# Counting graph edges in blocks of 16 destinations, with the degrees added on TensorE

### What does this kernel compute?

```python
loop = jnp.arange(n_nodes, dtype=edge_index.dtype)
row = jnp.concatenate([edge_index[0], loop])          # src
col = jnp.concatenate([edge_index[1], loop])          # dst
deg = jax.ops.segment_sum(jnp.ones_like(row, dtype=jnp.float32), row, num_segments=n_nodes)
dinv = jax.lax.rsqrt(deg)
norm = dinv[row] * dinv[col]
...
h = x @ W
msg = h[col] * norm[:, None]
out = jax.ops.segment_sum(msg, row, num_segments=n_nodes) + b
...
x = x + _L0_gnn_ref(_layernorm(x, axis=-1), edge_index, ...)
x = x + _L0_ffn_ref(_layernorm(x, axis=-1)[None], ...)[0]
```

### What does the change do?

Blocks hold 16 destinations in place of 32, so that there are 200 of them, eight to a tile of destinations, and the wide one-hot has 400 columns and one matmul. A loop pass handles one edge tile in place of four, and the number of passes is the exact number of tiles that reach the block. The one-hots lie in a ring of eight slots, whose slot is computed from a register (`c & 7`). PSUM holds four blocks in place of two. The adds on GpSimd are gone: TensorE multiplies each finished block's `counts` with the identity into a PSUM accumulator of 400 columns. The layernorm statistics of `x` move from before the loop to after it, and `x` from `AT` to `work`.

```diff
-WD = 32
+WD = 16
-GT = 4
-HT = 2
+RING = 8
+WBUF = 4
...
-            pool.wait_ge(win_out, WPT)
-            pool.tensor_copy(row_sums, counts[:, 0, :, :]).then_inc(summed, 1)
...
-                pool.tensor_tensor(row_sums, row_sums, counts[:, 1 - half, :, :], ALU.add).then_inc(summed, 1)
...
             dve.tensor_reduce(reach_1, reach, AX.X, ALU.max).then_inc(reach_set, 1)
-            dve.wait_ge(x_in, 32)
-            for tile in range(NT):
-                dve.bn_stats(stats[:, tile, :], x_all[:, tile, :]).then_inc(stats_set, 1)
...
                     with dve.Fori(0, n):
                         c = dve.snap(slot, min_val=0, max_val=MAXSTEPS)
-                        first = dve.snap(tile, min_val=0, max_val=ET - GT)
-                        for g in range(GT):
-                            if g % HT == 0:
-                                dve.wait_ge(oh_free, c + (g // HT + 1))
-
-                            dve.tensor_scalar(one_hots[:, g, 0:WCOL], iota16, win_keys[:, bass.ds(d * WPT + q, 1)],
-                                              edges[:, bass.ds(first + g, 1), 0], ALU.add, ALU.is_equal)
-                            last = dve.tensor_scalar(one_hots[:, g, WCOL:OHW], iota16[:, 0:P],
-                                                     edges[:, bass.ds(first + g, 1), 1], None, ALU.is_equal)
-                            if g % HT == HT - 1:
-                                last.then_inc(oh_ready, 1)
-                        dve.reg_add(slot, slot, GT // HT)
-                        dve.reg_add(tile, tile, GT)
+                        now = dve.snap(tile, min_val=0, max_val=ET - 1)
+                        place = c & (RING - 1)
+                        dve.wait_ge(oh_free, c + 1)
+                        dve.tensor_scalar(one_hots[:, bass.ds(place, 1), 0:WCOL].rearrange("p a c -> p (a c)"), iota16,
+                                          win_keys[:, bass.ds(d * WPT + q, 1)], edges[:, bass.ds(now, 1), 0],
+                                          ALU.add, ALU.is_equal)
+                        dve.tensor_scalar(one_hots[:, bass.ds(place, 1), WCOL:OHW].rearrange("p a c -> p (a c)"),
+                                          iota16[:, 0:P], edges[:, bass.ds(now, 1), 1], None,
+                                          ALU.is_equal).then_inc(oh_ready, 1)
+                        dve.reg_add(slot, slot, 1)
+                        dve.reg_add(tile, tile, 1)
+            dve.wait_ge(x_in, 32)
+            for tile in range(NT):
+                dve.bn_stats(stats[:, tile, :], x_all[:, tile, :]).then_inc(stats_set, 1)
...
-            def group(q, first):
+            def step(q, first):
                 c = pe.snap(slot, min_val=0, max_val=MAXSTEPS)
...
+                place = c & (RING - 1)
+                pe.wait_ge(oh_ready, c + 1)
+                pe.matmul(win_ps[:, q % WBUF, 0:WCOL],
+                          one_hots[:, bass.ds(place, 1), WCOL:OHW].rearrange("p a c -> p (a c)"),
+                          one_hots[:, bass.ds(place, 1), 0:WCOL].rearrange("p a c -> p (a c)"),
+                          start=first, stop=False, skip_group_check=True).then_inc(oh_free, 1)
+                pe.reg_add(slot, slot, 1)
...
+            def add_degrees(half, q):
+
+                mm = pe.matmul(deg_ps[:, 0:WCOL], ident16[:, :], counts[:, half, :, q * WD:(q + 1) * WD],
+                               start=False, stop=False, skip_group_check=True)
+                if q == WPT - 1:
+                    mm.then_inc(deg_added, 1)
...
                     window(d, q, n_of[q])
                     if not isinstance(d, int):
-                        for i in PIECES[q]:
-                            turn(d - 1, 1 - half, i)
+                        if q < TURNS:
+                            turn(d - 1, 1 - half, q)
+                        add_degrees(1 - half, q)
```

### What did one profiled run look like?

The page is one execution under the profiler, slowest core; times in us unless marked ns, Lnnn a source line. Parts: engine busy times, 40 slices in busy tenths (PEclk is TensorE's granted clock), DMA queues, the critical chain, the costliest instruction groups (busy, mean ns, idle before and its releaser), DMA issues. The chain is left out here.

```text
span 1827.6 us, 26565 instructions
## 1 busy us (share of the span) xinstructions
PE 1445.0 (79%) x7975; PEld 884.1 (48%) x7976; DVE 919.2 (50%) x2124; ACT 436.2 (24%) x734; POOL 353.7 (19%) x251
## 2 busy tenths in 40 slices
PE   2765665555464899879999989899999799439996
PEld 1222322323232455535555567455555688339996
DVE  7999999888888400631010025110100477427774
ACT  0012223333344100521010034110110333125552
POOL 0012123333422000300000033000000333244442
PEclk9988878787877899889999999899999899669998
DMA  2000000000000210740201055310020850535551
GB/s 79 0 1 0 0 0 0 0 0 0 0 0 1 73 53 0 209 145 0 71 35 52 12 161 153 110 49 22 35 64 0 263 158 22 168 101 166 164 154 56
DMA packets 107184, 117.77 MB, mean 64 GB/s; under 512 B 8256, under 2 KB 99108, under 8 KB 105977
## 3 DMA queue, kind: packets, MB, share of 16 engines
q1 hardware_dynamic: 102665, 108.49, 19.4%
q0 software_dynamic: 4464, 8.59, 1.5%
HBM read 69.08 MB, written 50.63 MB: 66 GB/s over the span
## 5 line engine op out<-in xcount | busy, mean ns | idle before, releaser
L1035 PE MATMUL banks<-AT,work 128*128 (+2 forms) x3220 | 615.3, 352 | 0.0
L469 PE MATMUL win_ps<-work 128*128 128x512 f16 (+1 forms) x1200 | 292.9, 378 | 225.6 <-DVE work L384 224.0
L1035 PEld LDWEIGHTS banks<-AT,work 128*128 (+1 forms) x3220 | 313.2, 97 | 301.1 <-issue 1.1
L382 DVE TENSOR_SCALAR work<-work,win_keys 128x800 f16<-128x800 f16 x600 | 411.4, 686 | 61.6 <-PE win_ps L469 37.5
L469 PEld LDWEIGHTS win_ps<-work 128*128 128x128 f16 x1200 | 107.2, 107 | 376.0 <-DVE work L384 308.0
L749 DVE TENSOR_SCALAR work<-banks,scale 128x446 f32<-128x446 f32 x30 | 20.5, 683 | 514.3 <-PE banks L1041 512.8
L304 POOL TENSOR_TENSOR work<-work 128x3200 f32<-128x3200 f32 x23 | 143.4, 6236 | 337.3 <-ACT work L419 337.3
L721 POOL TENSOR_TENSOR agg_lo<-work,agg_hi 128x512 fp32r<-128x512 f32 (+3 forms) x75 | 80.9, 1080 | 563.3 <-ACT agg_hi L888 563.3
L419 ACT ACTIVATE work<-win_ps 128x800 f16<-128x800 f32 x100 | 83.7, 837 | 425.1 <-PE win_ps L484 425.1
L384 DVE TENSOR_SCALAR work<-work 128x128 f16<-128x128 f16 x600 | 166.5, 278 | 0.0
L873 ACT ACTIVATE work<-banks,scale 128x447 f32<-128x447 f32 (+1 forms) x40 | 25.3, 634 | 534.6 <-PE banks L1041 530.8
(11 more groups left out here) (203 smaller groups left out, 1561.8 us busy)
## 6 DMA issues: line engine op xcount, KB each, us to landing
AT<-in_L_ffn_w SPq DMA_DIRECT2D x16, 1024.0 KB, 6.8
h_dram<-work SPq DMA_DIRECT2D x48, 256.0 KB, 2.6
work<-agg_dram SPq DMA_DIRECT2D x24, 512.0 KB, 4.3
agg_dram<-work SPq DMA_DIRECT2D x40, 223.0 KB, 3.2
work<-h_dram SPq DMA_DIRECT2D x8, 1088.0 KB
agg_dram<-work SPq DMA_DIRECT2D x30, 223.5 KB, 4.1
slots_in<-AT SPq DMA_DIRECT2D x1, 3870.0 KB
work<-slots_in SPq DMA_DIRECT2D x8, 387.0 KB
```

Of the source, the lines that this page charges most:

```text
L382: dve.tensor_scalar(one_hots[:, g, 0:WCOL], iota16, win_keys[:, bass.ds(d * WPT + q, 1)], edges[:, bass.ds(first + g, 1), 0], ALU.add, ALU ...
L469: mm = pe.matmul(win_ps[:, q % 2, a:b], one_hots[:, g, WCOL:OHW], one_hots[:, g, a:b], start=(first and g == 0), stop=False, skip_group_ch ...
L1035: pe.matmul(banks[:, c, 0:CS[c + 1] - CS[c]], parts[n % 2][:, part, bass.ds(d, 1), :].rearrange("p a f -> p (a f)"), AT[:, bass.ds(d, 1), ...
```

### How fast was the old version?

| what | before |
|---|---|
| time, median of 3 runs (lowest to highest) | 1830.96 us (1829.09 to 1832.65) |
| span of the profiled execution | 1827.6 us |
| mean granted TensorE clock | 0.912 |
| TensorE matmul busy | 1445.0 us (79%) |
| VectorE busy | 919.2 us (50%) |
| ScalarE busy | 436.2 us (24%) |
| GpSimd busy | 353.7 us (19%) |
| first one-hot of the count matrix starts at | 32.61 us |
| VectorE's first operation after the last one-hot starts at | 583.36 us |

### What did the forecast say?

VectorE was taken to pace the count-matrix stage: 384 us for tiles plus about 40 us for turns gives 424 us in place of 551, with the tail evening out. Predicted 1,700 us, range 1,620 to 1,790.

### Faster or slower?

New time over old: 1.0311, so slower.

The kernel became slower: 1887.65 us median (1886.64 to 1889.42, four runs) against 1831.34 us, a ratio of 1.0311 with a 95% interval of 1.0296 to 1.0325. The profiled execution spans 1887.7 us against 1827.6 us.

The account below looks back on a forecast made before the run.

Parts of the forecast that it names:

- The collision of GpSimd's adds with VectorE's one-hots: Count-matrix stage: each of 23 adds stretches a VectorE one-hot from 0.48 to 6.44 us; dropping them saves about 138 us.
- the price of a tile in the new loop: VectorE's loop in the count-matrix stage: 0.65 us a tile with a loop pass for each, 384 us for 590 tiles.
- only some 0.08 us extra: VectorE's loop before: one pass served four tiles and added only this much, because it hid under long operations.
- The datapath's price: VectorE's two one-hots per tile after: 0.26 us for 400 columns plus 0.16 us for 128, so 0.42 us.
- ScalarE's longer wait: Count-matrix stage before: ScalarE waits for VectorE longer than TensorE's 217.0 us.
- The turns between blocks: Count-matrix stage after, at about 199 block borders: about 40 us on top of the tiles' 384 us.
- The rival: VectorE's register work per pass takes over 0.9 us a tile; at 1.0 us, stage 630 us, kernel about 1,910; slower 0.07.

### Why was the prediction wrong?

The prediction was 1,700 us (1,620 to 1,790), with a chance of 0.92 for faster; the kernel took 1887.65 us, 3.1% more than before. The main cause: the new loop costs VectorE's sequencer (the part that works out registers, carries out branches and hands operations to the datapath) 0.92 us for every edge tile, more than the 0.55 us from the start of its two one-hot operations to their end, and 588 such passes are 541 us of a stage of 614.3 us. The stage is the building of the count matrix.

- **The collision of GpSimd's adds with VectorE's one-hots was read rightly, and a little small.** The forecast took off 138 us for them: 23 adds, each holding a one-hot for about 6 us more. The trace of the kernel before shows just that: beside each of the 23 adds one operation of VectorE, 20 times the wide one-hot and 3 times the narrow one, took 6.2 to 6.5 us. With the degrees alone moved to TensorE, the stage fell by 167 us (550.8 to 383.6) and the kernel from 1831.04 to 1659.52 us. Of the 167 us, 140 are busy time of the two one-hots. The other 28 us are idle time in front of the wide one-hot that went with the adds: 37.5 us put down to TensorE and 19.8 us to "issue" with the adds, 22.7 and 6.7 us without them. The Trainium skill (SBUF — State Buffer, "Who interferes with whom") says that VectorE in a mode that uses two ports contends with GpSimd for a shared pair of ports, and that whoever issues first keeps the pair for its whole instruction while the other is blocked. The trace agrees with the blocking: 6.44 us for a one-hot that started 0.01 us behind an add of 6.24 us, 0.48 us without. Which mode the one-hot ran in no run shows.
- **The step that failed is the price of a tile in the new loop, "I estimate 0.65 us a tile: 590 x 0.65 = 384 us".** It measured 0.92 us (0.93 at the median), 541 us for 588 tiles: 157 of the 190 us by which the stage missed its forecast of 424 us. The ground given for it was that a loop pass "cost only some 0.08 us extra" before, "because it hid under long operations". That 0.08 us was only what stuck out beyond the datapath's work. The sequencer's own work was some 1.7 us of a pass of 2.33 to 2.40 us for four tiles (an estimate from its rows and the shortest gaps between them), hence 0.43 us a tile, not 0.08 us a pass. The change more than doubled it. By the rows and their gaps, some 0.2 us of the increase is the ring slot: masking the counter and working out both output addresses. The larger part, some 0.28 us, is that counters, wait and branch now come with every tile instead of every fourth; the branch alone takes 0.19 us from its start to that of the next instruction. This split is an estimate from rows and was not run. The run with two tiles a pass fits it: there a pass took 1.35 us, so that a second tile in the same pass added 0.43 us and not 0.92. No run kept the new loop with blocks of 32, so what the smaller blocks cost by themselves stays open.
- **The datapath's price was nearly right and did not matter.** It was forecast as 0.42 us a tile; in the kernel with two tiles a pass the wide one-hots of one pass start 0.46 us apart. Two numbers of the working are not in the rows that it names: the 0.16 us between the starts of a narrow one-hot and the next wide one (the rows named have 0.24 us, at the end of a pass; other rows of the same trace have 0.16), and ScalarE's longer wait (425.1 us in that trace).
- **That the sequencer paces the loop was shown by three runs.** With the wide one-hot cut from 400 to 128 columns, the stage took the same 614.3 us. With six more register operations a pass, the pass went from 0.92 to 1.20 us and the kernel from 1887.65 to 2053.75 us, though the datapath stood idle for 0.37 us in each pass. With two tiles a pass, 1.35 us for both, the kernel took 1779.18 us. The Trainium skill (Perfetto Trace Analysis, "Sequencer Loop") says that a sequencer queues instructions for its engine and carries out control instructions itself. The trace agrees: it has rows of VectorE's sequencer for registers and branches, 481 ns in each pass, and between them gaps of 31 to 135 ns that are the same in most passes. The gap in front of the wait for a slot is among the short ones, 49 to 58 ns in every pass.
- **The turns between blocks were mis-sized too:** 40 us forecast, 73 us measured (what the 541 us leave of the 614.3). There are 200 blocks in place of 100. At each of the 24 changes of destination tile the sequencer loads 16 registers in 1.106 us, where it loaded 8 in 0.598 us, and the datapath stands idle for about 2.08 us.
- **The rival was named and underweighted.** "Register work per pass takes over 0.9 us a tile", with 1,910 us, had 0.07. It is what happened, at 0.92 us. Rows that price register instructions and the branch stood in the trace of the kernel before, under the source lines of the loop (58 ns, 57 ns, 50 ns and the others); the forecast uses none of them.
- **TensorE was not the limit.** At the start of every one of the 588 wide one-hots at most one earlier tile was not yet multiplied, with eight slots in the ring. Nor did its clock matter: between 300 and 400 us the granted clock averaged 0.69 in the kernel after and 1.00 in the one with narrow one-hots, with the same stage time.

### What carries over to other kernels?

A loop over registers has two times: the datapath's and the sequencer's. Add up the sequencer's own rows of one pass, plus the gaps between them, and compare that with the datapath's starts before making the operations shorter or the passes smaller. In these kernels the longer of the two set the pace: before, the datapath's 0.58 us a tile over some 0.43; after, the sequencer's 0.92 over 0.46. Split a change that removes a collision from one that rebuilds a loop: here the first alone was worth 171.5 us, and the rest of the change cost 228 us.

### What did the runs show that was not expected?

- Register operations differ widely in price: the fused instruction that advances the counters of a pass took 65 ns, and 264 ns once additions and subtractions of two registers were put into it.
- The row of the loop's compare and branch lasted 43 to 80 ns on VectorE, but with the gap of 135 ns behind it 0.19 us went by until the next instruction started. The Trainium skill (Advanced Engine Details and Errata, "Control Flow Timing") gives about 108 ns for a compare and branch. That is neither of the two, and for this loop the measured 0.19 us decide.
- "Issue" idle time, and idle time that the profile puts down to an engine that was long done, were both the sequencer at work here: with six more register operations "issue" in front of the wide one-hot rose from 183.6 to 405.9 us over the span, while the time put down to TensorE fell from 111.1 to 56.3 us.
- TensorE's granted clock was 1.00 (2.4 GHz) up to 300 us of the kernel after, with the engine 60 to 67% busy from 100 us on. From 400 to 500 us it averaged 0.56, most of the time at 1.2 GHz, and the engine was 71% busy. With the degrees alone moved the clock stayed at 1.00 up to 400 us, 78 to 86% busy from 100 us on. VectorE's pass did not follow it: its median was 0.93 us from 100 to 200 us and from 400 to 500 us of the kernel after.
